# State-space and graph layer on eight cores: the core's own block computed in fifth place with its carry added at the end, input terms on GpSimd, graph products spread over all blocks

**Trace summary.** The page is one execution under the profiler, slowest core; times in us unless marked ns, Lnnn a source line. Parts: engine busy times, 40 slices in busy tenths (PEclk is TensorE's granted clock), DMA queues, the critical chain, the costliest instruction groups (busy, mean ns, idle before and its releaser), DMA issues.

```text
span 371.6 us, 5398 instructions; the slowest of 8 cores (359.5 to 371.6 us)
## 1 busy us (share of the span) xinstructions
PE 304.1 (82%) x1504; PEld 260.3 (70%) x1504; DVE 236.0 (64%) x499; ACT 185.3 (50%) x343; POOL 93.3 (25%) x150
## 2 busy tenths in 40 slices
PE   0298997889998999798898959088429998999995
PEld 0287876668986878587776837075218887899995
DVE  1689789503464555959596883798598844366552
ACT  0575311120162757666775858186772721967350
POOL 1566676650101010101010000000058004952000
PEclk9999999989999999999999996777557888888887
DMA  7999999403000303030301103003000000000000
GB/s 180 286 326 337 345 338 345 161 2 113 0 2 1 116 3 116 1 118 0 117 3 54 63 0 118 0 2 116 4 2 0 1 0 2 1 2 0 2 3 33
DMA packets 6913, 30.77 MB, mean 83 GB/s; under 512 B 856, under 2 KB 1632, under 8 KB 4704
## 3 DMA queue, kind: packets, MB, share of 16 engines
q1 hardware_dynamic: 6448, 29.90, 24.2%
q10 hardware_dynamic: 432, 0.49, 0.7%
HBM read 29.86 MB, written 0.52 MB: 82 GB/s over the span
## 4 chain that ended last, share of the span: by engine, by line
PE 40%; DVE 20%; issue 12%; DMA 9%; SPq 8%; ACT 7%; POOL 2%; DVEq 1%; ACTq 0%; POOLq 0%
PE ps L64 14%; DMA arena<-adj_t 9%; PE ps L640 8%; PE ps L774 7%; DVE ps L1322 5%; SPq L445 5%; PE ps L751 3%; PE ps L731 3%; DVE arena L1308 3%; SPq L444 3%; PE ps L854 2%; DVE arena L1332 2%; ACT ps L1072 1%; DVE shared L1349 1%; DVE shared L1256 1%
## 5 line engine op out<-in xcount | busy, mean ns | idle before, releaser
L640 PE MATMUL ps<-zw,arena 128*128 128x256 f32 x512 | 120.0, 388 | 0.0
L640 PEld LDWEIGHTS ps<-zw,arena 128*128 128x128 f32 x512 | 97.2, 193 | 15.0 <-issue 2.3
L1322 DVE SCALAR_TENSOR_TENSOR ps<-shared,vec,ps 128x256 f32<-128x256 f32 x96 | 38.4, 481 | 19.0 <-ACT ps L1072 18.8
L1256 DVE TENSOR_REDUCE shared<-arena 128x256 f32<-128x2048 f32 x8 | 29.7, 3709 | 5.7 <-DMA arena<-adj_t 5.7
L64 PE MATMUL ps<-shared_parts,arena_parts 128*128 128x256 f32 x192 | 26.9, 305 | 0.5 <-DVE shared_parts L1540 0.5
L64 PE MATMUL ps<-arena_parts,shared_parts 128*128 128x256 f32 x192 | 26.9, 305 | 0.0
L731 PE MATMUL ps<-shared,win 128*128 128x256 f32 x112 | 26.7, 394 | 0.0
L64 PEld LDWEIGHTS ps<-shared_parts,arena_parts 128*128 128x128 f32 x192 | 26.2, 220 | 0.6 <-issue 0.6
L64 PEld LDWEIGHTS ps<-arena_parts,shared_parts 128*128 128x128 f32 x192 | 26.2, 220 | 0.4 <-issue 0.4
L774 PE MATMUL ps<-ones,ident 128*128 128x256 f32 x88 | 25.3, 459 | 0.0
L533 POOL TENSOR_SCALAR shared<-shared,vec 128x12 f32<-128x12 f32 x6 | 1.9, 318 | 92.4 <-DVE ps L1322 92.4
(11 more groups left out here) (181 smaller groups left out, 524.7 us busy)
## 6 DMA issues: line engine op xcount, KB each, us to landing
arena<-adj_t SPq DMA_DIRECT2D x16, 1024.0 KB, 32.1
arena<-w SPq DMA_DIRECT2D x16, 512.0 KB, 4.0
xrow<-x SPq DMA_DIRECT2D x4, 512.0 KB, 10.7
win<-w_in SPq DMA_DIRECT2D x1, 1024.0 KB, 31.2
wout<-w_out SPq DMA_DIRECT2D x1, 512.0 KB, 28.1
shared<-gnn_wt ACTq DMA_DIRECT2D x1, 256.0 KB, 7.0
wx<-w_x SPq DMA_DIRECT2D x1, 256.0 KB, 28.8
shared<-w_dt SPq DMA_DIRECT2D x1, 256.0 KB, 27.0
```

The lines of the kernel that those rows point to most:

```text
L640: ins = pe.matmul(ps[:, GNN_BANK[k], i * D:(i + 1) * D], arena[t // TB][:, j, (t % TB) * P:(t % TB + 1) * P], zw[:, j, :], start=start, st ...
L1256: dve.tensor_reduce(colsum[:, i % 2, 0, :], arena[b][:, HEAD:NT, :].rearrange("p j l -> p l j"), AX, ALU.add).then_inc(cols_summed, 1)
L1322: ins = dve.scalar_tensor_tensor(u, stage[:, i, j:j + BL], vcol(V_CW + TAPS * i + j), u, ALU.mult, ALU.add)
```

**Starting point.**

| What | Value |
|---|---|
| time, median of 3 runs | 366.9 us |
| the profiled execution, slowest core (core 7) | span 371.6 us, mean granted clock 0.891 |
| core 3 of the same execution | span 360.5 us, mean granted clock 0.935 |
| core 7, busy: PE / PEld / DVE / ACT / POOL | 304.1 / 260.3 / 236.0 / 185.3 / 93.3 us |
| core 3, 100 to 200 us: PE busy, clock | 90.4 us of 100, 1.00 |
| core 3, first product of the experts (L64) | starts at 307.54 us |
| core 3, last product of the output projection (L854) | ends at 299.45 us |
| input term, VectorE 128x1024 (L1339), while GpSimd is idle | 1.22 us |
| scan of the own block, four of 128x256 (L1349) | 2.68 us |

**Reference program.**

```python
# x [2048, 256], adj [2048, 2048]
x = x + relu((d * (adj + I) * d) @ layernorm(x) @ W.T + b)         # graph layer, d = rowsum ** -0.5
n = layernorm(x)
xr = rmsnorm(n, w1) @ W_in                                         # 256 -> 2 * 512
xs = silu(causal_conv4(xr[:, :512]) + conv_b);  res = xr[:, 512:]
dt, Bm, Cm = split(xs @ W_x)                                       # 32, 16, 16
delta = softplus(dt @ W_dt + b_dt)                                 # [2048, 512]
A = -exp(A_log)                                                    # [512, 16]
# dA_cs = exp(A * (sum of delta over the later rows)), dBu = delta * xs * Bm
y = (cumsum(dBu * dA_cs) / (dA_cs + 1e-12) * Cm).sum(states) + xs * Dp
x1 = (y * silu(res)) @ W_out + n
m = rmsnorm(x1, w2)
x = x + x1 + sum_e softmax(m @ W_gate)[e] * (silu(m @ W1[e] + b1[e]) @ W2[e] + b2[e])   # 8 experts
```

**Patch.**

- The blocks go in the order 0, 1, 2, 3, 7 (own), 4, 5, 6. The own block's scan starts from zero. Its decay up to each row is exp(-A * ...) from the reverse sum; at the end four operations on VectorE add decay times the last state of block 6, and four more multiply by one plus tanh. The tanh takes the later blocks' sum of delta through its bias.
- The gate, the skip term, the reverse sum, the flag on the other states and the scan of the late rows are made mid-way, and the late rows are finished on GpSimd.
- GpSimd makes both products of the input term (u * B, then * delta) of every block but 6, where it makes the first and VectorE the second.
- u, the input term and the state each have a place of their own per block in the arena that held the adjacency block; the scan carries straight from the state before, and the copy of the carry is gone. Two stage buffers take turns in the convolution.
- The 176 graph products that are left for the stage of the blocks are cut into pieces of 1 to 15 between the steps of blocks 0 to 5, with hand-set numbers, and the last go in behind the first steps of block 5.
- The orders on ScalarE, VectorE and GpSimd are written out by hand. ScalarE runs small unread operations that load a function's table ahead of its use.
- The experts' weights lie in other arena blocks and are loaded later, the last three when the output projection is done.
- Filler products: 8 + 20 + 12 instead of 20 + 12 + 12.

```diff
+LAST = OWN - 1
+
+
+SEQ = [0, 1, 2, 3, OWN, 4, 5, LAST]
+POS = {b: p for p, b in enumerate(SEQ)}
+
+
+HOME = [2, 3, 4, 5, 6, OWN, 0, 1]
...
-        UNITS = [[NT - 1]] + [[TB * b + t for t in range(TB)] for b in range(OWN)] + [[NT - 2]]
+        UNITS = [[NT - 1], [0, 1], [2, 3], [4, 5], [6, 7], [NT - 3, NT - 2], [8, 9], [10, 11], [NT - 4]]
...
+
+            def load_expert(e):
+                sync.dma_start(w1_of(e).rearrange("p (a n) -> p a n", a=CD), w1[e])\
+                    .then_inc(experts_loaded[e], 16)
+                sync.dma_start(w2_of(e), w2[e]).then_inc(experts_loaded[e], 16)
+
+            for p, b in enumerate(SEQ):
+                sync.wait_ge(xdbl_kept, p + 1)
                 sync.dma_start(bc_rows[:, b * BL:(b + 1) * BL], xdbl[DTR:XD, :]).then_inc(bc_saved, 16)
-
-            sync.wait_ge(inproj_done, CI * OWN)
+                if p >= 5:
+
+                    sync.wait_ge(scanned, CI * (POS[HOME[p - 5] + 1] + 1))
+                    load_expert(p - 5)
+            sync.wait_ge(inproj_done, CI * (POS[LAST - 1] + 1))
             sync.dma_start(b2_sb, b2).then_inc(b2_loaded, 16)
+            sync.wait_ge(scanned, CI * NB)
+            load_expert(3)
+            sync.wait_ge(yg_made, TB * CI)
+            load_expert(4)
+            sync.wait_ge(mamba_half, TB)
+            for e in range(5, NE):
+                load_expert(e)
...
+
+            def times_b(b):
+
+                pool.wait_ge(u_made, CI * (POS[b] + 1))
+                pool.wait_ge(b0_kept, POS[b] + 1)
+                timed[b] = me.did(pool.tensor_tensor(input_term(b), u_of(b),
+                                          b0_rows[POS[b] % 2].unsqueeze(1).broadcast_to([P, CI, BL]), ALU.mult))
+
+            def times_delta(b):
+
+                pool.wait_ge(delta_made, CI * (POS[b] + 1))
+                me.wait(timed[b])
+                pool.tensor_tensor(input_term(b), input_term(b), delta(b), ALU.mult).then_inc(bu0_made, 1)
...
+
+            def gate_decay():
+
+                pool.wait_ge(decays_done, CI)
+                me.wait(gated[0])
+                pool.tensor_tensor(decay_so_far, decay_so_far, gc, ALU.mult).then_inc(pg_made, 1)
+
+            def gate_state():
+
+                pool.wait_ge(scanned, CI * (POS[OWN] + 1))
+                me.wait(gated[0])
+                pool.tensor_tensor(state(OWN), state(OWN), gc, ALU.mult).then_inc(hg_made, 1)
+
...
+                pool.wait_ge(u_made, CI * NB)
+                pool.wait_ge(b0_kept, NB)
+                pool.tensor_tensor(input_term(LAST), u_of(LAST),
+                                   b0_rows[POS[LAST] % 2].unsqueeze(1).broadcast_to([P, CI, BL]), ALU.mult)\
+                    .then_inc(ub_made, 1)
...
+            for k in range(3):
+                root_of_unit(k)
+            root_of_unit(3)
+            move_halo(0)
+            root_of_unit(4)
+            move_halo(1)
+            root_of_unit(5)
+            move_halo(2)
+            times_b(1)
+            times_b(0)
+            times_delta(0)
+            times_delta(1)
+            root_of_unit(6)
+            times_b(3)
+            times_b(2)
+            times_delta(2)
+            move_halo(3)
+            late_decays()
+            times_b(OWN)
+            late_terms()
+            move_halo(4)
+            times_delta(3)
+            root_of_unit(7)
+            times_delta(OWN)
+            gate_c()
+            gate_state()
+            move_halo(5)
+            root_of_unit(8)
+            times_b(4)
+            times_delta(4)
+            gate_decay()
+            times_b(5)
+            times_delta(5)
+            late_times_c()
+            late_args()
+            last_times_b()
+            shift_late_args()
+            late_times_gate()
+            sum_late()
...
+            def gated_skip():
+
+                pe.wait_ge(gnn_read, NT)
+                pe.wait_ge(gs_made, CI)
+                pe.wait_ge(flag_made, 1)
+                for t in range(TB):
+                    for m in range(CI):
+                        pe.matmul(ps[:, t, 0:D], gs[:, m, t * P:(t + 1) * P], wout[:, m, :], start=(m == 0), stop=False,
+                                  skip_group_check=True)
...
-            gnn(23, 27)
-            at = 27
-            for b in range(OWN - 1):
-                due = NT * TB * b
-                cuts = [at + 3, max(at + 20, due), max(at + 22, due), max(at + 25, due)]
-                in_proj(b)
-                gnn(at, cuts[0])
-                if b:
-                    dt_proj(b - 1)
-                    first_b(b - 1)
-                gnn(cuts[0], cuts[1])
-                turn(b + 2)
-                gnn(cuts[1], cuts[2])
-                x_proj(b)
-                if b < OWN - 2:
-                    gnn(cuts[2], cuts[3])
-                at = cuts[3]
-            at = cuts[2]
-            gnn(at, len(later) - 2)
-            dt_proj(OWN - 2)
-            first_b(OWN - 2)
...
+            in_proj(0)
+            gnn(38, 42)
+            turn(2)
+            gnn(42, 49)
+            x_proj(0)
+            gnn(49, 53)
+            in_proj(1)
+            gnn(53, 56)
+            turn(3)
+            gnn(56, 60)
+            dt_proj(0)
+            gnn(60, 73)
+            first_b(0)
+            in_proj(2)
+            gnn(73, 75)
+            x_proj(1)
+            gnn(75, 86)
+            first_b(1)
+            gnn(86, 87)
+            turn(4)
+            gnn(87, 96)
+            dt_proj(1)
+            gnn(96, 97)
+            x_proj(2)
+            gnn(97, 102)
+            in_proj(3)
+            gnn(102, 105)
+            first_b(2)
+            gnn(105, 117)
+            dt_proj(2)
+            turn(5)
+            gnn(117, 119)
+            x_proj(3)
+            halo_proj(T_, preT_last)
             in_proj(OWN)
-            x_proj(OWN - 1)
+            first_b(3)
+            dt_proj(3)
+            gnn(119, 130)
             gate_proj()
-            dt_proj(OWN - 1)
-            first_b(OWN - 1)
+            gnn(130, 132)
             x_proj(OWN)
+            gnn(132, 136)
+            turn(6)
+            gnn(136, 139)
             dt_proj(OWN)
-
-
+            gnn(139, 144)
             first_b(OWN)
-            row_of_xdbl(ps[:, X_, 0:BL], NS).then_inc(c0_done, 1)
-            pe.wait_ge(late_spread, 3)
-            pe.wait_ge(gate_made, CI)
-            pe.matmul(ps[:, I_, 0:LC1 + LC], ones[DTR:XD, 0:P], late_flat[DTR:XD, :], start=True, stop=True,
-                      skip_group_check=True).then_inc(late_bc, 1)
-
-            pe.wait_ge(worst_made, 1)
-            pe.wait_ge(u_made, CI * NB)
-            pe.matmul(ps[0:1, 1, 0:P], worst[:, :], ident[:, :], start=True, stop=True,
-                      skip_group_check=True).then_inc(worst_turned, 1)
-
-
-            pe.wait_ge(gs_made, CI)
-            pe.wait_ge(gate_made, CI)
-            pe.wait_ge(delta_made, CI * NB)
+            gnn(144, 145)
+            spread_late(7)
+            in_proj(4)
+            gnn(145, 153)
...
+            gnn(153, 162)
+            x_proj(4)
+            gnn(162, 166)
+            turn_worst()
+            gnn(166, 169)
+            dt_proj(4)
+            turn(7)
+            gnn(169, 172)
+            in_proj(5)
+            gnn(172, 175)
+            first_b(4)
+            gnn(175, 176)
+            x_proj(5)
+            first_b(5)
+            dt_proj(5)
+            turn(8)
+            in_proj(LAST)
+            keep_clock(4)
+            keep_clock(4)
+            x_proj(LAST)
+            dt_proj(LAST)
+            first_b(LAST)
...
+            def decays_so_far():
+
+                act.wait_ge(r_made, 1)
+                act.wait_ge(decay_bias_made, 1)
+                act.wait_ge(bu0_made, POS[OWN] + 1)
+                act.wait_ge(scanned, CI * (POS[OWN] + 1))
+                for m in range(CI):
+                    act.activation(decay_so_far[:, m, :], rsum[:, m, :], ACT.Exp, scale=a_pos[:, m:m + 1],
+                                   bias=decay_bias[:, m:m + 1]).then_inc(decays_done, 1)
...
+            def last_tanh():
+
+                act.wait_ge(th_bias_made, 1)
+                for m in range(CI):
+                    act.activation(th0[:, m, :], rsum[:, m, :], ACT.Tanh, scale=ahalf_neg(ahalf, m, 0),
+                                   bias=th_bias[:, m:m + 1]).then_inc(th0_made, 1)
...
+            first_decay(4)
+            keep_xdbl(5)
+            decays_so_far()
+            soft_abs(5)
+            keep_preT(8)
+            soft_exp(5)
+            soft_log(5)
+            keep_b0(5)
             act.wait_ge(flag_made, 1)
             any_left = act.value_load(flag[0:1, 0:1])
+            take_inproj(LAST)
+            first_decay(5)
+            silu_u(LAST)
+            keep_xdbl(LAST)
+            soft_abs(LAST)
+            keep_b0(LAST)
+            soft_exp(LAST)
+            soft_log(LAST)
+            first_decay(LAST)
+            last_tanh()
+            late_tanh()
...
-            def make_du(b):
-
```

(243 more changed lines are left out.)

762 lines of the change are left out of this document (386 added, 376 removed).

**Estimate beforehand.** TensorE paces to about 200 us, then a chain of single steps; filling its holes ends graph products near 232 us and block 6's chain near 277, 22 us earlier. About 21 us less in all: 346 us, range 333 to 360.

**Effect.** New time over old: 4.218, so slower.

The changed kernel takes **1551.08 us** (median of 5 runs, 1546.42 to 1560.8), the kernel before 366.9 us: a ratio of 4.218, 95% interval 4.1997 to 4.2364. It is slower by 1184 us. The forecast was 346 us. In some runs of any of these kernels the cores of one die have a lower granted clock and the kernel takes longer; ranges and medians are over all runs, ratios leave such runs out, and so does a difference where it says so.

What follows compares the result with a forecast made beforehand.

Steps and rivals of the forecast that it cites:

- The strongest slower case: Blocks: fixed orders make engines wait, 3 us or more for each of eight; late rows end after scan; 371 us, slower 0.06.
- last graph product ends: Stage of the blocks: 120 us of graph products plus 10 to 15 us of waits, ending near 232 us.
- norm, transpose and copy of block 6: Chain of the one block left behind the last graph product: these steps take about 6.5 us.
- input projection to delta of block 6: Chain behind the last graph product: sized at the 28.9 us block 5 took with other work between its steps.
- last term, scan, own-block steps, last products: End of the last block's chain: 1.2, 2.7, 3.6 and 1.9 us, with waits 10 us.
- output projection ends: End of the last block's chain: near 277 us, 22 us earlier than the 299.4 us before.
- the idea that spread graph products fill TensorE: From 100 us on: all but block 6's projections can run beside graph products, filling TensorE's holes; put at 120 us.
- 127 us of products: Core 3, 100 to 270 us: about 610 records of products, about 0.208 us each at full clock.
- take back about the 2.4 us that VectorE saves: Input terms: two GpSimd products per block slow VectorE beside them by about as much as it saves.
- two long operations side by side: Input-term products: GpSimd takes 3.34 us for one, and beside it VectorE's took 3.20 us instead of 1.22.
- the late loads of the experts' weights: Expert loads, now later: claimed small beside their slack.
- The experts themselves: Behind the output projection: they stay as they are; a low clock at the tail may cost a few us.

**Why the prediction was wrong.**

**The main cause was not in the sum at all.** The failed step is a term that the forecast put at nothing without giving a reason: the flag. The flag says whether the states 1 to 15 still need their early rows; it is set, and the kernel then takes a long branch, when A times a sum of delta stays above -110 somewhere. The change makes this test in the middle of the kernel, with the reverse sum of delta, and the forecast has no word on what its value becomes there. Mid-way the later blocks are not done, so their sum is left out. With the own block's sum alone the values stay above the limit on four cores: -49.9, -60.5, -45.9 and -32.6 on cores 1, 2, 5 and 6, where the whole sum gives -855 and less (worked out from the inputs, not read on the chip). These four take the long branch of 120 passes, 9.69 us each, with TensorE idle, and the slowest core counts. Putting the test on the own block's sum alone, and nothing else of the change, into the old kernel took it from 368.5 to 1537.7 us on the same four cores. Putting the whole sum back into the changed kernel took that from 1551.1 to 366.0 us. That is the whole loss, shown from both sides.

**The strongest slower case was of another kind.** The forecast priced only engines that wait for each other in fixed orders and late rows that end behind the scan, at 371 us, and gave slower a chance of 0.06. The change of the test's operand is visible in the whole diff (the reverse sum starts from 0.0 instead of the later blocks' sum, and the products for the test still read it) and the price of the branch is the loop over 15 states and 8 blocks.

**Without the branch the gain was 3 us or so, not 21.** With the branch out of reach the kernel took 365.1 us, ratio 0.9933 (0.9895 to 0.9971). Term by term, on core 3 of that kernel:

| Step | Forecast | Measured |
|---|---|---|
| last graph product ends | 232 us | 234.3 us |
| norm, transpose and copy of block 6 | 6.5 us | 20.2 us |
| input projection to delta of block 6 | 28.9 us | 21.0 us |
| last term, scan, own-block steps, last products | 10 us | 16.1 us |
| output projection ends | 277 us | 291.9 us |
| the same, kernel before | 299.4 us | 299.4 us |

The place of the last graph product was right by 2 us, but in part by luck. The same product ends at 221.3 us with the input-term products on VectorE and at 216.9 us without them. With GpSimd making them, the idea that spread graph products fill TensorE held only up to 160 us: from 160 to 180 us TensorE was busy 14.4 of 20 us, and 19.7 of 20 in either of the other two kernels. The forecast's 127 us of products was also a little high. Its count of about 610 is the sum of stretches of 10 us, where a product on a border counts twice; the whole stretch from 100 to 270 us has 587.

The norm was mis-sized most. Two things lie in it. VectorE starts on the last graph rows only at 241.7 us, 7.4 us behind the last graph product, after a convolution and a delta in its fixed order; this wait is 7.4 us without the products as well (216.9 to 224.3 us), so the order makes it and not GpSimd. Then VectorE's small steps stand beside GpSimd. This is the timeline of core 7 of the changed kernel there (L588 and L595 are input-term products, L642 is the gate times the decay):

```profile
244.05 2.35 POOL L588 TENSOR_TENSOR arena<-arena,shared 128x1024 f32<-128x1024 f32 x1
...
244.33 2.34 DVE L1689 TENSOR_TENSOR dt_parts<-shared,dt_parts 32x256 fp32r<-32x256 f32 x1 [0.65 <-ACT shared L1306]
...
246.83 2.35 POOL L595 TENSOR_TENSOR arena<-arena 128x1024 f32<-128x1024 f32 x1 [0.43 <-ACT arena L1366]
246.85 2.34 DVE L1551 SCALAR_TENSOR_TENSOR qt<-qt,q 128x2 f32<-128x2 f32 x1
...
249.13 2.34 POOL L642 TENSOR_TENSOR arena<-arena,xrow 128x1024 f32<-128x1024 f32 x1
249.29 2.19 DVE L1553 SCALAR_TENSOR_TENSOR qr<-qt,qr 128x2 f32<-128x2 f32 x1
```

Three operations that take 0.41, 0.16 and 0.16 us alone take 6.9 us here, all on the way to block 6.

**The step that two products per block on GpSimd only "take back about the 2.4 us that VectorE saves" was mis-sized.** By it the move to GpSimd is neither gain nor loss. Leaving the 14 products out took the kernel from 365.1 to 339.4 us: they cost 25.7 us there, or 3.7 us for each of seven blocks. Making them on VectorE took about 349 us: they cost some 10 us there, or 1.4 us a block. So the move to GpSimd, a part of the change that was to help, lost about 16 us. Keeping them on GpSimd with no reader left 363.3 us, so about 24 of the 25.7 us are lost by working side by side.

The forecast had read two long operations side by side, of 3.34 us on GpSimd and 3.20 us on VectorE instead of 1.22. The 3.34 us are not the length of the product. Shortly ahead of them, on core 3 of the kernel before, VectorE does this:

```profile
273.44 1.46 DVE L1332 TENSOR_TENSOR arena<-arena,shared 128x1024 f32<-128x1024 f32 x1
```

GpSimd's product starts at 273.79 us beside it. By the lengths alone (2.35 us on GpSimd, 1.22 us on VectorE) it stood for about 1 us until VectorE's product had ended, and VectorE's next product, from 275.01 us, then stood about 2 us until GpSimd's had ended. What the forecast missed is that short operations stand as well, up to the whole 2.3 us of a product each, and that the norm of every block is a chain of them. On core 3 from 100 to 300 us its last steps (three on the root and the scaling, L1549, L1551, L1553 and L1624) take 26.6 us with the products on GpSimd and 8.3 us without.

The Trainium skill, in the page "SBUF — State Buffer", section "Who interferes with whom", calls the pair of ports that VectorE and GpSimd share an exclusive lock, and says that a VectorE instruction with two inputs in SBUF contends for it with a GpSimd instruction that reads SBUF, and that the order of issue decides which of them blocks. The trace agrees: the 128x4 step, with two inputs in SBUF, took 2.27 us beside a product of 2.34 us, against 0.16.

**What was right:** the late loads of the experts' weights cost nothing that shows; on core 3 TensorE waits for none of them. The experts themselves are nearly as before: on core 3 they take 55.5 us from their first product (at 300.0 us instead of 307.5) to the end of the kernel, 53.0 before. The granted clock from 300 to 320 us is 0.83, where the first 20 us of the experts had 1.00 before. So of the 7.5 us by which they start earlier, 5.0 are left.

What stays open: why some cores lie some 8 us above the others with the products on GpSimd. Where they fall behind can be read. With the branch out of reach, three cores of the profiled run (2, 5 and 7) end at 359 to 364 us and the other five at 352 to 356. From 100 to 160 us all have clock 1.00; from 160 to 220 us the three are granted 0.83 to 0.86 and the five 0.91 to 0.94, and their last graph product ends at 240 to 243 us instead of 233 to 237. Core 5 had also begun its first input projection 4 us later than core 6 (108.4 and 104.1 us). Behind the last graph product core 5 and core 6 take the same 57 to 58 us to the end of the output projection. The stretch from 160 to 180 us of core 5, of core 6, and of core 3 with the products on VectorE (length, then busy time and instructions of PE, PEld, DVE, ACT and POOL, then clock, DMA share, GB/s):

```profile
160.00:180.00 20.00, 14.45 (x62) 12.02 (x61) 15.98 (x40) 11.15 (x22) 5.01 (x3) 0.82 0.00 0
160.00:180.00 20.00, 14.43 (x72) 12.06 (x71) 14.30 (x41) 12.83 (x28) 2.37 (x1) 0.91 0.01 2
160.00:180.00 20.00, 19.66 (x103) 16.89 (x102) 19.07 (x43) 17.85 (x37) 0.00 (x0) 1.00 0.01 3
```

With the products on GpSimd, TensorE stands 5.6 us in this stretch and its clock falls; with the products on VectorE or left out all cores are granted 0.97 to 1.00 from 160 to 220 us. So a part of the 24 us can be this clock; how much wasn't measured. Why it falls further on some cores after the same idle time is not shown. Nor was a kernel run that has both the whole sum in the test and the products on VectorE, so what the change would give with both mended is not shown either.

**What to carry to other kernels.**

When a step is moved ahead of some of its inputs, ask first what its value becomes, and whether a branch hangs on it; a data-dependent branch is to be priced at its full length on the worst core, however unlikely it looks, and its test tried on the real inputs core by core. Here the late and exact test cost 0.9 us, which is within the noise, and the early one on a partial sum cost 1184 us. Work moved from VectorE to GpSimd is not free: count the small VectorE steps that lie in a chain beside it, each of which can cost a whole GpSimd instruction (2.3 us here), before the busy time that is saved.

**What the runs showed of the hardware.**

- A VectorE operation of 0.16 us (128x4 or 128x2, operands in SBUF) took 2.2 to 2.4 us when it fell on a GpSimd product of 128x1024 that took 2.35 us. Whole scans are stretched too: four of 128x256 took 4.64 us beside GpSimd's late-row steps, and 2.67 us alone.
- The convolution taps on VectorE, which read and write PSUM and have one input in SBUF, were not stretched: the 96 of core 3 average 480 ns with the products on GpSimd and 482 ns without. On core 7 twelve of them took 4.77 us with a product of 2.35 us beside them.
- The GpSimd product takes 2.35 us where VectorE's short steps are the ones that stand. The 128x1024 product that started 0.35 us behind one of VectorE's in the kernel before took 3.34 us.
- A pass of the long branch moves 256 KB in 4.4 us from issue to landing and takes 9.69 us in all. With TensorE idle for over 1100 us, its granted clock stands at 0.50, the lower of the two levels, 1.2 GHz, and is back at 0.93 on average in the 55 us of the experts.
